# Group 0 in halves, more norms as powers on GpSimd, and shared-expert units moved between transpositions and strips

## The chip, the core and the metric

The kernel runs on one core of one Trainium2 chip. The core has TensorE (PE, with its own track for weight loads), VectorE (DVE), ScalarE (ACT), GpSimd (POOL), SyncE (SP), which issues most transfers, and 16 DMA engines. Each engine works through its own list of instructions in order; between engines an instruction waits on semaphores that count what others have finished. The metric is the device time of one execution in microseconds (us).

## The reference

64 x 64 tokens of 128 features, in 32 tiles of 128 tokens. Two gated layers, each added to the residual stream: an attention without softmax over a context, and a mixture of eight experts with a shared expert.

```
x = x + tanh(g_xattn) * (Q + (tril(K K^T)) Q)     Q = layernorm(x), K = ctx, per block of 64 tokens
f = layernorm(x)
shared   = silu(f @ sw1.T) @ sw2.T                hidden width 512
logits   = f @ gate_w.T                           8 experts
gates    = softmax of the top 2 logits
selected = sum over the 2 experts of gate * (silu(f @ w1[e].T) @ w2[e].T)
x = x + tanh(g_ffn) * (shared + selected)
```

## The kernel before

The 32 tiles are worked in 8 groups of 4. The kernel is written engine by engine, each engine's list in an order laid down by hand; nothing reorders it. It has two phases.

**First phase.** For each group g:
- `statistics1` (DVE) takes mean and variance of the four tiles (BN_STATS, then BN_AGGR).
- `norm1` (POOL) makes 1/sqrt(var + eps) with one power instruction (L448) and shift = -mean * rstd with a multiplication (L449). This is done so for groups 0 to 3 only. `for_power` (DVE, two short instructions) lays out what the power reads.
- `centre_and_scale` (ACT, L551) writes q, the normed tiles.
- `score` (PE, L949 and L953) makes K K^T of the four tiles plus the identity, `mask_scores` (DVE, L699) masks it, `apply_scores` (PE, L963) multiplies it with q, and `residual` (DVE, L707) adds the product to the residual stream `xres` and takes the second statistics.
- `norm2` (POOL) does the second norm for groups 0 and 1. All other norms are made by `norms` (DVE, L684 to L691): thirteen instructions, a root by iteration, once for two groups' second and two later groups' first norms (`pairs_done` counts these).
- `normalise` (ACT, L561) writes n; `transpose_n` (PE, L970) transposes it, `evacuate_nT` (ACT, L566) copies it out, `logit_strips` (PE, L978), `evacuate_strips` (ACT, L571) and `logits` (PE, L984) give the experts' logits.
- `choose` (DVE, L722 to L739) finds the top two experts, `positions` (PE, L992 to L995) and `place` (DVE) give each token its row in the experts' buffer, and POOL scatters the tiles there, one indirect transfer for each tile and expert (L494). Behind each second scatter stands `pause`, a memset of a scratch tile (L500), for groups 0 to 6.

The shared expert's work is cut into 64 units (`shared_units`): even ones are a product of 128 x 128 weights with 512 columns (L1015), whose result ACT takes through silu to sT (L580); odd ones are four accumulating products for one tile (L1023). They fill PE's list between the other work: UNTIL says up to which unit each step goes. A step s of PE's list is the loop `for s in range(GROUPS)`: transposition, strips, logits and positions of group s, score and product of later groups, and 6 or 7 units. Before that loop stand scores of groups 0 to 2, products of groups 0 and 1 and `keep_warm`, products of zeros (L1030).

**Second phase.** From 101.5 us on PE runs the experts on blocks of 128 gathered rows (L1083, L1109, L1132), ACT and POOL scale and scatter the results, and SP loads and stores. It waits for the tables that DVE makes from the positions, for the scattered rows and for the end of PE's first list.

Of the kernel before, what the change touches and what calls it, by code (L numbers as in the profile page):

```python
# [5 lines left out]
def flamingo_gated_moe(nc, xP, ctxT, g_both, sw1T, sw2T, w1T, w2T, gateT, outP):  # L6
# [66 lines left out]
    LAST = GROUPS - 1  # L73

# [36 lines left out]
    with stack:  # L111
# [196 lines left out]


# [8 lines left out]
        def units_of(step):  # L318
            return range(UNTIL[step - 1] if step else 0, UNTIL[step])
# [104 lines left out]
        def _(pool):  # L424
# [21 lines left out]
            def norm(slot_kind, done):  # L446
                slot, kind = slot_kind
                chained(pool.tensor_tensor(rstd[:, slot, kind], var_eps[:, slot, kind], minus_half[:, :], ALU.pow))  # L448
                pool.tensor_tensor(shift[:, slot, kind], neg_mean[:, slot, kind], rstd[:, slot, kind], ALU.mult).then_inc(done, 1)  # L449

            def norm1(g):
                pool.wait_ge(stats1_done, g + 1)
                norm(first(g), shift1_done)

            def norm2(g):
                pool.wait_ge(stats2_done, g + 1)
                norm(second(g), shift2_done)
# [78 lines left out]
        def _(act):  # L536
# [6 lines left out]
            def centre_and_scale(g):  # L543
                slot, kind = first(g)
                if g < GROUPS // 2:
                    act.wait_ge(shift1_done, g + 1)
                else:
                    act.wait_ge(pairs_done, g // 2 - 1)
                at_least(act, attn_psum, g - 1)
                for t in range(G):  # L550
                    act.activation(q[:, g % 2, t * D:(t + 1) * D], xres[:, tile(g, t)], ACT.Identity,  # L551
                                   bias=shift[:, slot, kind, t:t + 1], scale=rstd[:, slot, kind, t:t + 1]).then_inc(q_done, 1)

            def normalise(g):
                slot, kind = second(g)
                if g < 2:
                    act.wait_ge(shift2_done, g + 1)
                else:
                    act.wait_ge(pairs_done, g // 2)
                for t in range(G):  # L560
                    act.activation(n[:, g * G + t, 0:D], xres[:, tile(g, t)], ACT.Identity,  # L561
                                   bias=shift[:, slot, kind, t:t + 1], scale=rstd[:, slot, kind, t:t + 1]).then_inc(n_done, 1)
# [23 lines left out]
            centre_and_scale(0)  # L586
# [5 lines left out]
            centre_and_scale(1)  # L592
            normalise(0)
            centre_and_scale(2)
            for s in range(GROUPS):
# [3 lines left out]
                if s % 2 == 0:  # L599
                    if s == 0:  # L600
                        normalise(1)
# [3 lines left out]
                    if s > 0 and in_range(s + 1):  # L605
                        normalise(s + 1)
                else:
# [5 lines left out]
                after_units(some[4:])  # L613
# [39 lines left out]
        def _(dve):  # L653
# [7 lines left out]
            def mean_variance(g, slot_kind, which, part_done):  # L661
                slot, kind = slot_kind
                for t in range(G):
                    dve.bn_stats(stats[:, which, g % 2, t, :], xres[:, tile(g, t)]).then_inc(part_done, 1)  # L664
                dve.wait_ge(part_done, G * (2 * g + 1))
                for t in range(G):
                    dve.bn_aggr(mv[:, slot, kind, t, :], stats[:, which, g % 2, t, :]).then_inc(part_done, 1)
                dve.wait_ge(part_done, G * (2 * g + 2))

            def for_power(slot_kind):  # L670
                slot, kind = slot_kind
                dve.tensor_scalar(neg_mean[:, slot, kind], mv[:, slot, kind, :, 0], -1.0, None, ALU.mult)
                return dve.tensor_scalar(var_eps[:, slot, kind], mv[:, slot, kind, :, 1], EPS, None, ALU.add)

            def statistics1(g):
                dve.wait_ge(x_in[load_of[g]], 16)
                mean_variance(g, first(g), 0, stats1_part)

# [15 lines left out]
            def mask_scores(g):  # L694
                if g == 0:
                    dve.wait_ge(consts_ready, 1)
                at_least(dve, attn_psum, g - 1)
# [5 lines left out]
            def residual(g):  # L703
                if g == 0:
                    dve.wait_ge(tanh_done, 1)
                dve.wait_ge(attn_psum, g + 1)
                dve.scalar_tensor_tensor(out=xres[:, group(g)], in0=ps_q[:, :], scalar=tanh_g[:, 0:1],  # L707
                                         in1=xres[:, group(g)], op0=ALU.mult, op1=ALU.add).then_inc(x1_done, 1)
                dve.wait_ge(x1_done, g + 1)
                mean_variance(g, second(g), 1, stats2_part)  # L710
# [498 lines left out]
```

## Time and profile before

| | us |
|---|---|
| median of 3 runs | 272.92 |
| lowest and highest | 270.57 and 274.36 |
| the profiled execution's own time | 271.99 |
| span of the profiled execution | 270.2 |
| PE busy in the span | 238.8 |
| DVE, ACT, POOL busy in the span | 117.2, 131.2, 161.8 |

The time is a little longer than the span, by what lies around the program's own instructions. A busy share is a mean over two phases: in the second one PE is busy without a gap for most of the time, in the first one it waits in places. PE's records are modelled at their ends, so a wait that starts on PE can show as idle time on the engine that needs PE's answer.

### The profile page before, as it was taken

Reading aid. Unit: us, or ns where it says so; the run is one execution under the profiler, and the core shown is the slowest. Engines: PE = TensorE matmul, PEld = TensorE weight load, DVE = VectorE, ACT = ScalarE, POOL = GpSimd, SP = SyncE. Lnnn points to the kernel's source line nnn. Section 1 sums busy time; section 2 is a strip of 40 time slices with the busy share of each in tenths; the row PEclk is TensorE's granted clock in tenths of the full one; section 3 lists DMA queues with packets and bytes.
Section 4 is the critical chain, followed back from the end, with each engine's and each line's share of the span. In section 5 each row is a group of like instructions: output and inputs, shape, how many; then the busy total and the mean of one; then the engine's idle time right before and its main releaser. Section 6 shows DMA issues by size and latency. Waiting matters only on the chain.

```text
span 270.2 us, 5980 instructions
## 1 busy us (share of the span) xinstructions
PE 238.8 (88%) x1686; PEld 202.6 (75%) x1686; DVE 117.2 (43%) x532; ACT 131.2 (49%) x302; POOL 161.8 (60%) x213
## 2 busy tenths in 40 slices
PE   8989889398859979999469699999999999999983
PEld 4746566176736658988358579999999999999953
DVE  3779949547662336708732033321112222227413
ACT  1576375147615543434143244455655555555650
POOL 4666878785870865266755756775555545546540
PEclk9999999779977999999959979999999999999999
DMA  5994111111645311365335645556767777789944
GB/s 165 336 426 166 55 58 46 55 44 41 204 100 146 123 44 44 85 160 146 117 108 134 148 139 151 148 141 184 211 200 207 220 207 215 218 241 381 306 157 155
DMA packets 30175, 43.47 MB, mean 161 GB/s; under 512 B 5200, under 2 KB 16208, under 8 KB 29888
## 3 DMA queue, kind: packets, MB, share of 16 engines
q1 hardware_dynamic: 25248, 33.13, 42.0%
q0 software_dynamic: 4320, 9.41, 9.9%
q10 hardware_dynamic: 576, 0.54, 0.6%
q8 instruction: 15, 0.25, 0.4%
q14 instruction: 16, 0.13, 0.2%
HBM read 30.45 MB, written 12.62 MB: 159 GB/s over the span
## 4 chain that ended last, share of the span: by engine, by line
PE 73%; issue 7%; DVE 7%; ACT 5%; another core or an unknown queue 4%; DMA 2%; POOL 1%; POOLq 0%; DVEq 0%; SPq 0%; ACTq 0%
PE bank L1132 23%; PE bank L1109 23%; PE bank L1023 8%; PE bank L1015 7%; PE bank L1083 3%; PE bank L1030 2%; ACT n L561 2%; DVE stats L664 2%; PE bank L953 2%; PE bank L963 1%; PE bank L978 1%; ACT q L551 1%; DMA nT<-y_rows 1%; DMA y_rows<-y,dest 1%
## 5 line engine op out<-in xcount | busy, mean ns | idle before, releaser
L521 POOL DMA_INDIRECT y_rows<-y,dest x71 | 69.9, 984 | 60.0 <-ACT y L632 50.3
L1132 PE MATMUL bank<-w,hT 128*128 x568 | 76.7, 280 | 6.3 <-issue 5.9
L494 POOL DMA_INDIRECT expert_rows<-n,slot x64 | 62.8, 981 | 30.6 <-issue 17.2
L1132 PEld LDWEIGHTS bank<-w,hT 128*128 128x128 f32 x568 | 72.3, 195 | 10.9 <-issue 9.4
L1109 PE MATMUL bank<-xT,w_ring 128*128 128x128 f32 (+1 forms) x432 | 76.6, 315 | 3.3 <-ACT hT L626 3.3
L1109 PEld LDWEIGHTS bank<-xT,w_ring 128*128 128x128 f32 x432 | 60.9, 195 | 5.6 <-issue 3.4
L626 ACT ACTIVATE hT<-bank 128x512 f32<-128x512 f32 x71 | 42.3, 596 | 32.9 <-PE bank L1109 15.7
L894 DVE COPY xT<-bank 128x512 f32<-128x512 f32 (+2 forms) x19 | 12.5, 655 | 94.7 <-PE bank L1083 53.1
L632 ACT ACTIVATE y<-bank,gate 128x128 f32<-128x128 f32 x71 | 26.1, 367 | 41.5 <-PE bank L1132 26.9
L1023 PEld LDWEIGHTS bank<-sw,sT 128*128 128x128 f32 x224 | 31.4, 207 | 9.3 <-issue 9.2
L1023 PE MATMUL bank<-sw,sT 128*128 128x128 f32 x224 | 32.3, 291 | 0.0
L1015 PE MATMUL bank<-nT,sw 128*128 128x512 f32 x56 | 31.4, 649 | 0.0
L580 ACT ACTIVATE sT<-bank 128x512 f32<-128x512 f32 x28 | 16.5, 593 | 22.3 <-PE bank L1015 13.7
L561 ACT ACTIVATE n<-xres,shift,rstd 128x128 f32<-128x128 f32 x32 | 13.1, 482 | 4.7 <-POOL shift L449 3.2
L664 DVE BATCH_NORM_STATS2 stats<-xres 128x6 f32<-128x128 f32 x64 | 13.9, 280 | 3.2 <-DMA xres<-in_xP 2.9
L551 ACT ACTIVATE q<-xres,shift,rstd 128x128 f32<-128x128 f32 x32 | 13.1, 480 | 3.6 <-POOL shift L449 3.6
L500 POOL MEMSET spacer<- 128x400 f32 x31 | 14.0, 450 | 0.0
L1083 PE MATMUL bank<-ident,x_ring 128*128 128x128 f32 x71 | 10.9, 273 | 0.0
L978 PE MATMUL bank<-nT,gT 128*32 128x128 f32 x64 | 3.6, 301 | 8.2 <-ACT nT L566 6.2
L1015 PEld LDWEIGHTS bank<-nT,sw 128*128 128x128 f32 x56 | 9.6, 212 | 1.6 <-issue 1.1
L911 DVE TENSOR_TENSOR xres<-xres,nT 128x512 f32<-128x512 f32 x7 | 4.8, 699 | 11.2 <-DMA nT<-y_rows 11.1
L1030 PE MATMUL bank<-warm 128*128 128x512 bf16 x28 | 8.6, 451 | 1.3 <-DVE warm L848 1.3
(148 smaller groups left out, 221.0 us busy)
## 6 DMA issues: line engine op xcount, KB each, us to landing
w_ring<-in_w1T SPq DMA_DIRECT2D x54, 256.0 KB
x_ring<-expert_rows SPq DMA_DIRECT2D x71, 72.5 KB
w<-in_w2T SPq DMA_DIRECT2D x2, 1024.0 KB, 12.3
kT<-y_rows SPq DMA_DIRECT2D x8, 256.0 KB
out<-xres SPq DMA_DIRECT2D x8, 256.0 KB
nT<-y_rows SPq DMA_DIRECT2D x7, 256.0 KB, 2.9
xres<-in_xP SPq DMA_DIRECT2D x3, 512.0 KB, 6.5
kT<-in_ctxT SPq DMA_DIRECT2D x3, 512.0 KB, 7.0
```

The lines of the kernel that those rows point to most:

```text
L494: pool.indirect_dma_start(out=x_dram[:, :], out_offset=bass.IndirectOffsetOnAxis(ap=slot[:, i, k:k + 1], axis=0), in_=n[:, i, :], in_offse ...
L521: pool.indirect_dma_start(out=y_dram[:, :], out_offset=bass.IndirectOffsetOnAxis(ap=dest[:, b:b + 1], axis=0), in_=y[:, j], in_offset=None ...
L561: act.activation(n[:, g * G + t, 0:D], xres[:, tile(g, t)], ACT.Identity, bias=shift[:, slot, kind, t:t + 1], scale=rstd[:, slot, kind, t: ...
L580: act.activation(sT[:, g % 2, j // 2], ps_sup[i % 2][:, :], ACT.Silu).then_inc(sT_done, 1)
L626: act.activation(hT[:, b % H_SLOTS], ps_up(b)[:, :], ACT.Silu).then_inc(hT_done, 1)
L632: act.activation(y[:, b % Y_RING], ps_y(b), ACT.Copy, scale=gate[:, b:b + 1]).then_inc(y_done, 1)
L664: dve.bn_stats(stats[:, which, g % 2, t, :], xres[:, tile(g, t)]).then_inc(part_done, 1)
L1015: pe.matmul(ps_sup[i % 2][:, :], sw1[:, j // 2 * P:(j // 2 + 1) * P], nT[:, group(g)], start=True, stop=True).then_inc(sup_psum, 1)
L1023: last = pe.matmul(ps_so[g - 1][:, cols], sT[:, (g - 1) % 2, c, cols], sw2[:, c * D:(c + 1) * D], start=(c == 0), stop=(c == HC - 1))
L1083: last = pe.transpose(ps_x[:, i * P:(i + 1) * P], x_ring[:, j, 0:D], ident[:, :])
L1109: last = pe.matmul(ps_up(b)[:, j * width:(j + 1) * width], w1_ring[:, w % W_RING, c * P:(c + 1) * P], xT[:, s % X_SETS, i * P:i * P + widt ...
L1132: last = pe.matmul(ps_y(b), hidden(b, c), w2[:, ds(at + c * D, D)], start=(c == 0), stop=(c == HC - 1))
```

## The change

- **Halves.** Group 0 goes in halves of two tiles through statistics, first norm, q, product with the scores, residual, second norm and normalising. The product's second half goes to another PSUM bank (`ps_attn`). Semaphore counts are shifted by one for it (`count_of`).
- **Order of the head.** ACT does the tanh of the gates first. PE goes scores 0, product 0, score 1, transposition 0, score 2, strips 0; product, q and residual of group 1 follow behind the strips or logits of group 0. The zero products are 8, 6, 8 and 3 instead of 8, 8, 3, 5 and 4.
- **Powers.** The first norms of groups 0 to 5 and the second norms of groups 0 to 3 are powers on POOL (7 and 5 instructions pairs with the halves); `norms` on DVE runs from step 3 on only. Five of the powers stand among the scatters of group 0, the block constants behind them. The pauses among the scatters of groups 0 to 3 are gone.
- **Units.** In each step one shared unit stands between transposition and strips, and the score of group s + 3 stands behind the strips. Step 1 takes its units in the order 9, 11, 8, 10, 13, 12.

ScalarE's list from its first activation on, before (q: first norm applied; n: second norm applied; nT, strips: copies out of PSUM; sT: silu of a shared unit):

```order
L551 ACTIVATE q<-xres,shift,rstd 128x128 x4
L588 ACTIVATE tanh_g<-tanh_g 128x2
L590 ACTIVATE half_g<-tanh_g 128x1
L551 ACTIVATE q<-xres,shift,rstd 128x128 x4
L561 ACTIVATE n<-xres,shift,rstd 128x128 x4
L551 ACTIVATE q<-xres,shift,rstd 128x128 x4
L566 ACTIVATE nT<-bank 128x512
L571 ACTIVATE strips<-bank 128x128
L561 ACTIVATE n<-xres,shift,rstd 128x128 x4
```

and ScalarE's list from the same place on in the change:

```order
L613 ACTIVATE tanh_g<-tanh_g 128x2
L615 ACTIVATE half_g<-tanh_g 128x1
L576 ACTIVATE q<-xres,shift,rstd 128x128 x4
L587 ACTIVATE n<-xres,shift,rstd 128x128 x4
L592 ACTIVATE nT<-bank 128x512
L597 ACTIVATE strips<-bank 128x128
L576 ACTIVATE q<-xres,shift,rstd 128x128 x4
L606 ACTIVATE sT<-bank 128x512 x2
L576 ACTIVATE q<-xres,shift,rstd 128x128 x4
L606 ACTIVATE sT<-bank 128x512 x2
L587 ACTIVATE n<-xres,shift,rstd 128x128 x4
```

q of groups 1 and 2, which stood ahead of nT of group 0, now stand behind its strips; n of group 1 stands behind both.

TensorE's list of step 2 before, up to its positions (scores L949 and L953, product L963, up and down units L1015 and L1023):

```order
L970 MATMUL bank<-ident,n 128x128 x4
L949 MATMUL bank<-ident 128x512
L953 MATMUL bank<-kT 128x128 x4
L978 MATMUL bank<-nT,gT 32x128 x4
L963 MATMUL bank<-q,scores 128x128 x4
L984 MATMUL bank<-ident,strips 128x128
L1015 MATMUL bank<-nT,sw 128x512
L1023 MATMUL bank<-sw,sT 128x128 x4
L1015 MATMUL bank<-nT,sw 128x512
L992 MATMUL bank<-tally,before 128x32
```

and TensorE's list of the same step in the change:

```order
L1042 MATMUL bank<-ident,n 128x128 x4
L1087 MATMUL bank<-nT,sw 128x512
L1050 MATMUL bank<-nT,gT 32x128 x4
L1018 MATMUL bank<-ident 128x512
L1022 MATMUL bank<-kT 128x128 x4
L1056 MATMUL bank<-ident,strips 128x128
L1033 MATMUL bank<-q,scores 128x128 x4
L1095 MATMUL bank<-sw,sT 128x128 x4
L1087 MATMUL bank<-nT,sw 128x512
L1064 MATMUL bank<-tally,before 128x32
```

A unit has taken the score's place behind the transposition, and the score stands behind the strips.

The core of the diff:

```diff
+    POWERS1, POWERS2 = 6, 4
...
+        def tiles_of(g, half):
+            return range(G) if half is None else range(half * G // 2, (half + 1) * G // 2)
+
+        def ps_attn(half):
+            return ps_so[1] if half == 1 else ps_q
+
+        def count_of(g, half=None):
+            return half + 1 if half is not None else g + 2 if g >= 0 else 0
...
+            units = range(UNTIL[step - 1] if step else 0, UNTIL[step])
+            return [9, 11, 8, 10, 13, 12] if step == 1 else list(units)
...
-            norm1(0)
+            norm1(0, 0)
+            norm1(0, 1)
+            routing_constants()
+            norm2(0, 0)
+            norm2(0, 1)
             norm1(1)
-            routing_constants()
-            norm2(0)
             norm1(2)
             norm2(1)
-            norm1(3)
-            block_constants()
             for g in range(GROUPS):
                 pool.wait_ge(slots_done, g + 1)
                 for i, (t, k) in enumerate([(t, k) for t in range(G) for k in range(K if g < GB else 1)]):
                     scatter_x(g, t, k)
-                    if i % 2 == 1 and g < GROUPS - 1:
+                    if (g, i) == (0, 0):
+                        norm1(3)
+                    if (g, i) == (0, 1):
+                        norm2(2)
+                    if (g, i) == (0, 3):
+                        norm1(4)
+                    if (g, i) == (0, 5):
+                        norm2(3)
+                        norm1(5)
+                    if i % 2 == 1 and GB <= g < GROUPS - 1:
                         pause()
+                if g == 0:
+                    block_constants()
...
-            centre_and_scale(0)
             act.wait_ge(g_in, 16)
             act.activation(tanh_g[:, :], tanh_g[:, :], ACT.Tanh).then_inc(tanh_done, 1)
...
+                if s == 0:
+                    centre_and_scale(1)
+                    after_units(some[:4])
+                    centre_and_scale(2)
+                    after_units(some[4:])
+                    normalise(1)
+                elif s == 1:
+                    after_units(some[:3])
+                    centre_and_scale(3)
+                    after_units(some[3:4])
+                    normalise(2)
+                    after_units(some[4:])
+                    centre_and_scale(4)
+                elif s == 2:
+                    after_units(some[:4])
+                    normalise(3)
+                    centre_and_scale(5)
+                    after_units(some[4:])
...
-            statistics1(0)
-            for_power(first(0)).then_inc(stats1_done, 1)
-            statistics1(1)
-            for_power(first(1)).then_inc(stats1_done, 1)
+            statistics1(0, 0)
+            statistics1(0, 1)
             mask_scores(0)
+            raw_statistics1(1)
+            residual(0, 0)
+            residual(0, 1)
+            end_statistics1(1)
             mask_scores(1)
-            residual(0)
-            for_power(second(0)).then_inc(stats2_done, 1)
             statistics1(2)
...
+                if s == 0:
+                    choose(0)
+                    residual(1)
+                    place(0)
+                    statistics1(3)
+                    mask_scores(3)
+                    residual(2)
+                elif s == 1:
+                    choose(1)
+                    statistics1(4)
+                    place(1)
+                    mask_scores(4)
+                    residual(3)
+                    statistics1(5)
...
             keep_warm(8)
             score(0)
+            keep_warm(6)
+            apply_scores(0)
+            score(1)
             keep_warm(8)
-            score(1)
-            apply_scores(0)
-            keep_warm(3)
+            transpose_n(0)
+            score(2)
+            logit_strips(0)
+            some = units_of(0)
+            shared_units(some[:2])
+            logits(0)
+            shared_units(some[2:4])
             apply_scores(1)
-            score(2)
-            keep_warm(5)
-            for s in range(GROUPS):
+            shared_units(some[4:6])
+            positions(0)
+            shared_units(some[6:])
+            score(3)
+            apply_scores(2)
+            some = units_of(1)
+            shared_units(some[:1])
+            transpose_n(1)
+            shared_units(some[1:2])
+            logit_strips(1)
+            shared_units(some[2:3])
+            logits(1)
+            apply_scores(3)
+            shared_units(some[3:4])
+            score(4)
+            shared_units(some[4:5])
+            positions(1)
+            shared_units(some[5:])
+            for s in range(2, GROUPS):
                 some = units_of(s)
                 if s % 2 == 1 and in_range(s + 2):
                     apply_scores(s + 2)
                 transpose_n(s)
-                if s == 0:
-                    keep_warm(4)
-                elif in_range(s + 3):
+                shared_units(some[:1])
+                logit_strips(s)
+                used = 1
+                if in_range(s + 3):
                     score(s + 3)
                 else:
-                    shared_units(some[:1])
-                logit_strips(s)
...
```

## Rows read from the trace of the kernel before

**Rows 1.** The page, part 1: busy time, share of the span and instructions of each engine.

```profile
PE 238.8 (88%) x1686; PEld 202.6 (75%) x1686; DVE 117.2 (43%) x532; ACT 131.2 (49%) x302; POOL 161.8 (60%) x213
```

**Rows 2.** Stretches of steps 2, 3, 5, 6: length, busy (instructions), clock, DMA, GB/s.

```profile
core 0: us, PE busy (x) PEld busy (x) DVE busy (x) ACT busy (x) POOL busy (x), PEclk, DMA share, GB/s
34.80:45.20 10.40, 9.83 (x74) 7.49 (x75) 5.94 (x33) 7.32 (x18) 8.35 (x11) 1.00 0.17 53
45.20:61.40 16.20, 11.22 (x59) 7.24 (x59) 8.67 (x53) 5.24 (x12) 12.60 (x17) 0.79 0.15 50
...
71.90:86.30 14.40, 10.46 (x57) 7.65 (x55) 6.20 (x37) 5.37 (x11) 7.10 (x9) 0.76 0.44 105
86.30:93.30 7.00, 6.60 (x51) 4.61 (x50) 3.10 (x22) 4.39 (x10) 4.45 (x6) 1.00 0.48 155
```

**Rows 3.** The same view, the two stretches of low clock.

```profile
50.20:57.00 6.80, 5.08 (x20) 3.02 (x21) 5.77 (x38) 1.47 (x3) 5.38 (x7) 0.53 0.17 55
...
77.50:84.20 6.70, 5.32 (x19) 4.29 (x20) 2.55 (x20) 2.27 (x6) 2.51 (x4) 0.53 0.57 128
```

**Rows 4.** Transfers by issue: size, us from issue to landing.

```profile
tanh_g<-in_g_both ACTq DMA_DIRECT2D x1, 1.0 KB, 4.3
```

**Rows 5.** Timeline, 4 to 20 us: start, us, engine, line, operation, tiles, count, [idle before].

```profile
4.53 0.87 DVE L664 BATCH_NORM_STATS2 stats<-xres 128x6 f32<-128x128 f32 x4 [2.90 <-DMA xres<-in_xP]
5.44 0.38 DVE L667 BATCH_NORM_AGGREGATE mv<-stats 128x2 f32<-128x6 f32 x4
...
6.18 1.05 POOL L448 TENSOR_TENSOR rstd<-var_eps,minus_half 128x4 f32<-128x4 f32 x1 [2.02 <-DVE var_eps L673]
...
7.31 0.20 POOL L449 TENSOR_TENSOR shift<-neg_mean,rstd 128x4 f32<-128x4 f32 x1
...
8.90 0.20 POOL L460 MEMSET before<- 128x128 bf16 x1
...
11.60 0.10 POOL L475 MEMSET unused<- 128x1 f32 x1
...
14.38 1.65 ACT L561 ACTIVATE n<-xres,shift,rstd 128x128 f32<-128x128 f32 x4 [3.18 <-POOL shift L449]
...
15.93 1.63 ACT L551 ACTIVATE q<-xres,shift,rstd 128x128 f32<-128x128 f32 x4
...
17.47 0.57 ACT L566 ACTIVATE nT<-bank 128x512 f32<-128x512 f32 x1
...
18.77 1.05 PE L953 MATMUL bank<-kT 128*128 128x128 f32 x8
...
19.66 0.27 PE L984 MATMUL bank<-ident,strips 128*128 128x128 f32 x1
```

**Rows 6.** Timeline, 25 to 46 us, PE and one row of DVE.

```profile
25.26 0.60 PE L970 MATMUL bank<-ident,n 128*128 128x128 f32 x4
...
27.95 1.02 PE L1015 MATMUL bank<-nT,sw 128*128 128x512 f32 x2
28.81 1.05 PE L1023 MATMUL bank<-sw,sT 128*128 128x128 f32 x8
...
32.65 0.17 DVE L691 SCALAR_TENSOR_TENSOR shift<-mv,rstd 128x16 f32<-128x16 f32 x1
...
34.76 0.19 PE L992 MATMUL bank<-tally,before 128*128 128x32 bf16 x1 [1.40 <-DVE tally L739]
...
34.87 0.63 PE L970 MATMUL bank<-ident,n 128*128 128x128 f32 x4
...
37.06 0.43 PE L978 MATMUL bank<-nT,gT 128*32 128x128 f32 x8 [0.36 <-issue]
...
45.24 0.60 PE L970 MATMUL bank<-ident,n 128*128 128x128 f32 x4
```

**Rows 7.** Timeline of ACT, 49 to 55 us.

```profile
50.56 0.60 ACT L566 ACTIVATE nT<-bank 128x512 f32<-128x512 f32 x1 [3.06 <-remote]
```

**Rows 8.** Timeline of POOL, 40 to 47 us.

```profile
41.60 0.96 POOL L494 DMA_INDIRECT expert_rows<-n,slot  x1 [0.30 <-issue]
...
43.28 0.96 POOL L494 DMA_INDIRECT expert_rows<-n,slot  x1 [0.28 <-issue]
```

More of the change, by code:

```diff
@@ L444, in _, with norm, norm1, norm2 @@
             pool.memset(unused[:, 0:1], 0.0).then_inc(consts_ready, 1)
-            def norm(slot_kind, done):
+            def norm(slot_kind, tiles, done):
                 slot, kind = slot_kind
[L448 to L457, printed above, removed]
+                t = slice(tiles[0], tiles[-1] + 1)
+                chained(pool.tensor_tensor(rstd[:, slot, kind, t], var_eps[:, slot, kind, t], minus_half[:, t], ALU.pow))
+                pool.tensor_tensor(shift[:, slot, kind, t], neg_mean[:, slot, kind, t], rstd[:, slot, kind, t], ALU.mult)\
+                    .then_inc(done, 1)
+            def norm1(g, half=None):
+                pool.wait_ge(stats1_done, count_of(g, half))
+                norm(first(g), tiles_of(g, half), shift1_done)
+            def norm2(g, half=None):
+                pool.wait_ge(stats2_done, count_of(g, half))
+                norm(second(g), tiles_of(g, half), shift2_done)
             def routing_constants():
@@ L659, in chained, with raw_statistics, aggregate @@
                 dve.wait_ge(route, step[0])
-            def mean_variance(g, slot_kind, which, part_done):
+            def raw_statistics(g, half, which, part_done):
+                for t in tiles_of(g, half):
+                    dve.bn_stats(stats[:, which, g % 2, t, :], xres[:, tile(g, t)]).then_inc(part_done, 1)
+            def aggregate(g, half, slot_kind, which, part_done):
                 slot, kind = slot_kind
[L663 to L666, printed above, removed]
+                tiles = tiles_of(g, half)
+                earlier = 2 * (G * g + tiles[0])
+                dve.wait_ge(part_done, earlier + len(tiles))
+                for t in tiles:
@@ L681, in norms, with end_statistics1, statistics1 @@
+            def end_statistics1(g, half=None):
+                aggregate(g, half, first(g), 0, stats1_part)
+                if g < POWERS1:
+                    for_power(g, half, first(g)).then_inc(stats1_done, 1)
+            def statistics1(g, half=None):
+                raw_statistics1(g, half)
+                end_statistics1(g, half)
             def norms(slots, kinds):
@@ L701, in mask_scores, with residual @@
                                   mask[:, :].unsqueeze(1).to_broadcast([P, G, P]), ALU.mult).then_inc(scores_done, 1)
-            def residual(g):
+            def residual(g, half=None):
                 if g == 0:
                     dve.wait_ge(tanh_done, 1)
[L706 to L710, printed above, removed]
+                tiles = tiles_of(g, half)
+                here = slice(tiles[0] * D, (tiles[-1] + 1) * D)
+                cols = slice(g * GW + here.start, g * GW + here.stop)
+                dve.wait_ge(attn_psum, count_of(g, half))
+                dve.scalar_tensor_tensor(out=xres[:, cols], in0=ps_attn(half)[:, here], scalar=tanh_g[:, 0:1],
+                                         in1=xres[:, cols], op0=ALU.mult, op1=ALU.add).then_inc(x1_done, 1)
+                dve.wait_ge(x1_done, count_of(g, half))
+                raw_statistics(g, half, 1, stats2_part)
+                aggregate(g, half, second(g), 1, stats2_part)
+                if g < POWERS2:
+                    for_power(g, half, second(g)).then_inc(stats2_done, 1)
             def add_shared(g):
@@ L958, in apply_scores @@
                 pe.wait_ge(scores_done, g + 1)
-                at_least(pe, x1_done, g)
-                for t in range(G):
-                    pe.wait_ge(q_done, G * g + t + 1)
-                    cols = slice(t * P, (t + 1) * P)
-                    last = pe.matmul(ps_q[:, cols], scores[:, g % 2, cols], q[:, g % 2, cols], start=True, stop=True)
-                last.then_inc(attn_psum, 1)
+                at_least(pe, x1_done, count_of(g - 1))
+                for half in (0, 1) if g == 0 else (None,):
+                    for t in tiles_of(g, half):
+                        pe.wait_ge(q_done, G * g + t + 1)
+                        cols = slice(t * P, (t + 1) * P)
+                        last = pe.matmul(ps_attn(half)[:, cols], scores[:, g % 2, cols], q[:, g % 2, cols], start=True, stop=True)
+                    last.then_inc(attn_psum, 1)
             def transpose_n(g):
@@ L968, in transpose_n @@
                 for t in range(G):
+                    if g == 0 and t == G // 2:
+                        keep_warm(3)
                     pe.wait_ge(n_done, G * g + t + 1)
```

92 lines of the change are left out of this document (41 added, 51 removed).

## The prediction

> **What bounds the kernel now.** I read the busy line of the page first, then the stages one by one, then the order of time in the first 40 us, then the rows of the long stages. TensorE is busy in 88% of the span [rows 1], so on the whole it is the bound. What a change of the first phase can win is the time in which TensorE waits there, because the expert phase behind it stays as it is and begins when TensorE has worked off the first phase's list. The steps of that phase are not alike [rows 2]: step 2 takes 10.40 us and holds 9.83 us of TensorE's work, step 6 takes 7.00 us and holds 6.60, but step 3 takes 16.20 us and step 5 takes 14.40 us with hardly more to do. These two lose about 6 us each. Their loss is odd: the transposition of step 3 stands at 45.24 [rows 6], and ScalarE begins to copy it out at 50.56, after 3.06 us of idling for which no releaser is found [rows 7]. TensorE's answers come late there, and behind the idle time the granted clock is 0.53, the lower level of 1.2 GHz for nearly all of it, for 6.80 and 6.70 us [rows 3].
>
> **The head: the first group in halves.** Before, the statistics of four tiles take 0.87 us and their aggregation 0.38 us, and POOL starts the power at 6.18, 1.65 us after 4.53 [rows 5]. Two tiles take half of 0.87 and of 0.38 less, so the power starts at 5.55. A power of two columns instead of four has no row. It is at most 1.05 us, the four-column power, and at least 0.20 us, the four-column multiplication on the same engine [rows 5]. If 0.20 us is what an instruction costs before its elements, half of the rest is left: 0.20 + 0.85/2 = 0.62 us. I take that, as the two instructions have the same operands' shapes, and keep 1.05 us as the dear end (0.4 us later for every half). The first factor and shift are there at 5.55 + 0.62 + 0.08 + 0.20 = 6.45. ScalarE now does the two small gate operations first; their transfer, issued at about 1.7, takes 4.3 us [rows 4], and with 0.4 us for both ScalarE is free at about 6.5, so it does not hold the group up. From there I followed the first group's chain with the durations of rows 5 and the halves of them:
> - q of the second half ends at 8.3 and its product at 8.95; the two half residuals with their statistics end at 9.9 and 11.3 on VectorE, which does them in turn.
> - POOL's constants (from 8.90 to 11.70 before, 2.8 us) now stand ahead of both second norms and end at 10.25, so the norms end at 11.2 and 12.3.
> - Normalising ends at 13.2 instead of 14.38 + 1.65 = 16.03, and the copy to nT starts at 13.6 at once, where q of group 2 stood ahead of it before and pushed it to 17.47. It ends at 14.2 instead of 18.04.
> - With the score of group 2 (1.05 us and a start of 0.2) and the strips between, the logits end at 16.45 instead of 19.93: **3.5 us ahead**, or 2.1 us if a half power costs the whole 1.05 us.
>
> The zero products (6, 8 and 3) stand in waits of this chain that are longer than they are, so I cost them at nothing; their cover is the wait for the halves.
>
> **What pays for it.** Group 1 goes from the front to the back: its q ran on ScalarE before normalising, now it follows the strips of group 0 (15.7 to 17.3). Its product, its residual and its norm follow at 18.15, 20.8 and 22.2, so normalising of group 1 ends at 23.9 and its transposition at 24.2 instead of 25.86 [rows 6]: 1.7 us ahead. Then TensorE's product of group 3 waits: its q has the strips, a copy and its own 1.65 us on ScalarE to go through and ends at 28.65; TensorE is there at 26.55 and loses about 1.5 us.
>
> **Powers on POOL.** Step 1 loses VectorE's chain for four norms, thirteen instructions that end at 32.82. Its worth is what waited behind it: 1.40 us of TensorE's idle time before the positions of step 1 [rows 6]. This goes. Against it VectorE does twelve short copies more, of 0.1 us, beside other work. POOL does five more norms of 1.05 + 0.08 + 0.20 = 1.3 us among the scatters of group 0 and drops 16 pauses of 0.42 us [rows 8]: 6.5 against 6.7 us, even. What is queued behind POOL's new waits is the last six scatters of group 0 and all that follow; by the even sum they end as before, and TensorE asks for the experts' rows only when its first phase is worked off, at about 101 us. That slack is their cover; without it each late scatter costs its 1.3 us. So the transposition of step 2 ends at 33.7 instead of 34.87 + 0.63 = 35.50 [rows 6], **1.8 us ahead**, or 0.3 us with the dear power.
>
> **A shared unit between transposition and strips.** In step 2 ScalarE has q of group 4 (1.65 us) ahead of the copy to nT. The copy ends at 36.1 and the strips at 36.65, against 37.06 + 0.43 = 37.49 [rows 6]. TensorE has one unit of 0.86 us as cover where it had a score of 1.26 us, and the score comes behind the strips: ahead 0.84 us, but 0.4 us of work behind. In step 3 the product waits for q of group 5, which now stands behind normalising, and the transposition begins at about 45.15 against 45.24. **The lead is gone**: ScalarE has about 7 us of copies, norms and q in a step, all in one another's way. With the dear power step 3 begins 1.2 us late. In step 4 the shorter cover costs 0.4 us; in step 6 a unit now covers a wait for the strips' copy of the same size. Sum: 271.99 us of the profiled execution - 0.1 + 0.4 - 0.4, about **271.8**; from dependencies alone 270.0 (the lead of 1.8 us kept) to 273.4. The profiled execution lies 0.9 us below the median of the three runs and inside their spread.
>
> **The rivals.**
> - *Another late stretch.* POOL scatters through both long steps. Now groups 1 to 3 scatter without pauses: the next starts 0.96 + 0.30 us later, where behind a pause it was 1.68 us [rows 8]. If dense scattering is what delays TensorE's answers, the stretch from 41 to 72 us gets worse and one more step is lost: 16.20 - 10.40 = 5.8 us or 14.40 - 7.00 - 0.9 (one unit more) = 6.5 us [rows 2]. Time: 278, slower. It decides once a third long step shows. For it: place and rate. Against it: step 2 ran among scatters at the old rate and lost only 10.40 - 9.83 = 0.57 us, and the powers spread out those of group 0. The Trainium skill (SBUF — State Buffer, section "Who interferes with whom") says that a DMA never contends with a compute engine and that TensorE waits on nobody. By that rule this case falls and 271.8 stays; the rows show late answers and no cause, so it keeps a chance.
> - *The long steps shrink.* With a unit in the wait TensorE idles less and the clock stays up. 5.08 and 5.32 us of work were done at the lower level [rows 3]; half of that comes back, 5.2 us: 266.6. For it: the low clock stands right behind the idle time in both. Against it: the cover is one unit of 0.86 us in a wait of over 4 us, and the late answers come first. The Trainium skill (TensorE: Matmul & The Clock Gate, section "Part 1: The HAM clock gate") says that the low clock is the default state and activity releases it; the rows agree.
> - *The lead is kept.* If q of groups 4 and 5 fits into ScalarE's gaps, 1.8 to 3.5 us stay: about 269.
> - *The halves do nothing*, as a half power costs a whole one: 273.2, inside the range.
>
> **Chances and numbers.** A measurement of this kernel can tell about 2% (5.4 us) from no change. The forecast, no real change, 270 to 274: 0.50. The lead kept: 0.12. The long steps shrink, 263 to 268: 0.20. Another late stretch, 275 to 281: 0.18. Faster by over 2% (under 267.5) takes nearly all of the third case and a little of the lead: 0.21. Slower by over 2% (over 278.4) takes more than half of the last, and a little for a long step moved into the expert phase: 0.14. Within 2%: 0.65. The range leaves out about a tenth on each side: 265.5 to 278.5.
>
> **What would show it.** Logits of group 0 at 16 to 18 us, not 20; a power of two columns of about 0.6 us; the transposition of step 2 at 33 to 35 us, that of step 3 within 1 us of 45. Wrong would be: no long step in the first phase (then the late answers hang on something that this change removes), or three of them; a lead of over 3 us at step 3, which would mean that ScalarE's order does not pace steps 1 to 3; or TensorE waiting for rows of the experts behind the first phase, which would make the scatters the bound.

## The result: 1.4% slower, and the loss is one stretch in steps 3 and 4

The changed kernel takes **275.85 us** (median of 10 runs, 274.21 to 278.07), the kernel before 272.75 us in its 10 runs beside it (270.57 to 275.18): ratio 1.0136, 95% interval 1.009 to 1.0182. The forecast was 271.8, no real change; the time lies inside the range, on the slow side, but the interval leaves no change out. The profiled execution has a span of 274.7 us against 270.2. (Ratios here are made from the runs of a kernel that lie near its fastest, so they can differ from those of the medians.)

The busy line of the page, against [rows 1]:

```profile
PE 239.6 (87%) x1683; PEld 203.9 (74%) x1683; DVE 116.9 (43%) x532; ACT 131.8 (48%) x302; POOL 162.1 (59%) x209
```

No engine has more than 1 us more to do than before; the loss is waiting. The steps of the changed kernel, in windows (us, busy time and instructions of each engine, granted clock, DMA share, GB/s); they answer to [rows 2]:

```profile
core 0: us, PE busy (x) PEld busy (x) DVE busy (x) ACT busy (x) POOL busy (x), PEclk, DMA share, GB/s
32.90:44.30 11.40, 10.00 (x73) 7.63 (x72) 10.31 (x60) 8.15 (x19) 8.42 (x16) 1.00 0.08 29
44.30:60.30 16.00, 8.80 (x60) 5.69 (x58) 7.34 (x44) 3.22 (x8) 12.06 (x15) 0.88 0.29 84
60.30:81.10 20.80, 13.46 (x71) 10.53 (x71) 8.61 (x44) 7.60 (x19) 11.62 (x13) 0.68 0.34 98
81.10:89.80 8.70, 8.23 (x56) 5.73 (x57) 6.63 (x41) 6.09 (x14) 4.42 (x6) 1.00 0.56 125
89.80:97.30 7.50, 6.73 (x49) 4.59 (x48) 2.38 (x18) 4.67 (x10) 5.16 (x7) 1.00 0.56 178
...
56.40:73.40 17.00, 7.86 (x39) 6.58 (x39) 4.60 (x29) 7.13 (x17) 10.44 (x11) 0.50 0.17 55
```

and step 4 of the kernel before, which the prediction did not show:

```profile
61.40:71.90 10.50, 9.51 (x76) 7.63 (x75) 8.16 (x43) 7.26 (x19) 7.18 (x9) 1.00 0.46 134
```

Step 3 is as long as before (16.0 against 16.2). Step 5 has lost its late stretch (8.7 against 14.4), but step 4, which had none, takes 20.8 instead of 10.5. The five steps take 64.4 us against 58.5; the change had started them 1.9 us ahead, so step 7 begins 4.0 us late, and the span ends 4.5 us late. The lower clock now lasts 17 us in one piece, where [rows 3] has 6.8 and 6.7.

The stretch itself, in the timeline of the changed kernel (start, length, engine, line, operation, tiles, [idle before and its releaser]):

```profile
46.15 0.96 POOL L507 DMA_INDIRECT expert_rows<-n,slot  x1 [0.30 <-issue]
47.42 0.96 POOL L507 DMA_INDIRECT expert_rows<-n,slot  x1 [0.30 <-issue]
...
52.93 0.18 PE L1064 MATMUL bank<-tally,before 128*128 128x32 bf16 x1
...
53.03 1.10 PE L1087 MATMUL bank<-nT,sw 128*128 128x512 f32 x2
59.10 0.69 ACT L609 ACTIVATE kT<-bank,tanh_g 128x512 f32<-128x512 f32 x1 [7.22 <-remote]
60.31 1.53 PE L1042 MATMUL bank<-ident,n 128*128 128x128 f32 x4 [6.17 <-issue]
...
67.61 0.17 DVE L811 COPY count_early<-bank 128x8 f32<-128x8 f32 x1 [15.25 <-remote]
67.65 0.60 ACT L606 ACTIVATE sT<-bank 128x512 f32<-128x512 f32 x1 [4.31 <-remote]
68.14 0.59 ACT L592 ACTIVATE nT<-bank 128x512 f32<-128x512 f32 x1
68.79 0.65 PE L1050 MATMUL bank<-nT,gT 128*32 128x128 f32 x8 [5.23 <-ACT nT L592]
```

TensorE computes the positions of group 3 at 52.9; VectorE, which waits for nothing else, goes on at 67.61, more than 14 us later. The unit behind them (53.03) and the transposition of step 4 (60.31) reach ScalarE at 67.65 and by 68.14. Three results, on which TensorE began to work at 52.9, 53.0 and 60.3, are taken up within 0.53 us: this looks like notices of finished work that came late and in a bunch. This is the sign of [rows 7], three times as long.

The trace's record of semaphore updates narrows it down. The update that tells of these positions stands at 67.58, 14.40 us behind the end that the profile models for them (53.18); the updates on record by VectorE, ScalarE and GpSimd in the first phase all stand at the end of one of their instructions, at most 0.5 us behind it. Nor are the transfers backed up: the DMA engines are 17% busy in this stretch, and each of the 14 scatters from 47.42 to 63.86 starts its last packet 1.88 to 1.94 us after its own start. So among the engines it is TensorE's answers alone that are late. As its ends are modelled, the trace can't tell whether its work ended late or only the notice of it.

Meanwhile GpSimd sends scatters 1.27 us apart without a gap, from 44.85 to 65 us, where every second one stood 1.68 us behind the last before [rows 8].

### The profile page after: what moved, and what is told of

It is laid out like the page before. It is cut to its first block, busy times and chain, and to the rows that moved or that the text cites. A ratio compares the mean times of both kernels' runs of the same rounds, so it can differ in the third digit from the quotient of the medians.

```text
span 274.7 us, 5964 instructions
## 1 busy us (share of the span) xinstructions
PE 239.6 (87%) x1683; PEld 203.9 (74%) x1683; DVE 116.9 (43%) x532; ACT 131.8 (48%) x302; POOL 162.1 (59%) x209
## 4 chain that ended last, share of the span: by engine, by line
PE 74%; another core or an unknown queue 8%; ACT 6%; issue 5%; DVE 2%; POOL 2%; DMA 1%; ACTq 0%; DVEq 0%
PE bank L1220 24%; PE bank L1197 23%; PE bank L1087 7%; PE bank L1095 7%; PE bank L1171 3%; PE bank L1033 2%; ACT n L587 2%; PE bank L1022 2%; PE bank L1259 1%; ACT q L576 1%; DMA xres<-in_xP 1%; PE bank L1050 1%; POOL rstd L460 1%; ACT sT L691 1%
## 5 line engine op out<-in xcount | busy, mean ns | idle before, releaser
L1220 PE MATMUL bank<-w,hT 128*128 x568 | 78.5, 284 | 10.1 <-issue 6.2
L1220 PEld LDWEIGHTS bank<-w,hT 128*128 128x128 f32 x568 | 74.3, 200 | 13.7 <-issue 12.1
L963 DVE COPY xT<-bank 128x512 f32<-128x512 f32 (+2 forms) x19 | 12.5, 656 | 96.7 <-PE bank L1171 49.9
L1095 PEld LDWEIGHTS bank<-sw,sT 128*128 128x128 f32 x224 | 29.1, 197 | 7.9 <-issue 7.8
L1095 PE MATMUL bank<-sw,sT 128*128 128x128 f32 x224 | 30.9, 282 | 1.0 <-issue 1.0
L606 ACT ACTIVATE sT<-bank 128x512 f32<-128x512 f32 x28 | 16.5, 592 | 29.4 <-PE bank L1087 16.2
L1087 PE MATMUL bank<-nT,sw 128*128 128x512 f32 x56 | 29.4, 608 | 0.0
L460 POOL TENSOR_TENSOR rstd<-var_eps,minus_half 128x4 f32<-128x4 f32 (+1 forms) x12 | 11.0, 919 | 9.6 <-DVE var_eps L720 9.3
L1042 PE MATMUL bank<-ident,n 128*128 128x128 f32 x32 | 7.7, 315 | 8.7 <-issue 6.2
L1042 PEld LDWEIGHTS bank<-ident,n 128*128 128x128 f32 x32 | 4.3, 146 | 13.1 <-issue 10.4
L1033 PEld LDWEIGHTS bank<-q,scores 128*128 128x128 f32 x64 | 9.4, 208 | 3.5 <-issue 2.5
L1033 PE MATMUL bank<-q,scores 128*128 128x128 f32 x64 | 10.8, 309 | 1.0 <-ACT q L576 1.0
```

Source lines behind the costliest of these rows:

```text
L606: act.activation(sT[:, g % 2, j // 2], ps_sup[i % 2][:, :], ACT.Silu).then_inc(sT_done, 1)
L1033: last = pe.matmul(ps_attn(half)[:, cols], scores[:, g % 2, cols], q[:, g % 2, cols], start=True, stop=True)
L1087: pe.matmul(ps_sup[i % 2][:, :], sw1[:, j // 2 * P:(j // 2 + 1) * P], nT[:, group(g)], start=True, stop=True).then_inc(sup_psum, 1)
L1095: last = pe.matmul(ps_so[g - 1][:, cols], sT[:, (g - 1) % 2, c, cols], sw2[:, c * D:(c + 1) * D], start=(c == 0), stop=(c == HC - 1))
L1220: last = pe.matmul(ps_y(b), hidden(b, c), w2[:, ds(at + c * D, D)], start=(c == 0), stop=(c == HC - 1))
```

## The experiments

Theory 1: scatters that follow one another closely delay TensorE's answers, and the pauses that the change took out were what held this down. Its rivals: 2, the padding rows, now sent in the middle; 3, the new order of the lists; 4 (later), the time of the norms on GpSimd. Each set ran on one chip. The kernel before took 272.47, 282.20, 271.60, 282.07 and 281.47 us beside sets 1 to 5, so kernels are best compared inside a set. The change itself ran only beside the first measurement (the kernel before at 272.75) and in set 3, so where set 1 is compared with its 275.85, that is a comparison across sets. The one trace of the kernel before is of a run of 271.99 us; none was taken where it needs 282.

### Set 1: pauses, padding, spacing

**Pauses back.** `if i % 2 == 1 and GB <= g < GROUPS - 1` becomes `if i % 2 == 1 and g < GROUPS - 1`.

> The change, with the pauses back behind every second scatter of groups 0 to 3. Theory 1 (scatters without pauses make TensorE's answers late): the scatters from 45 us on are 1.48 us apart on the mean instead of 1.27, the two waits of 7 and 8 us in step 3 and 4 become shorter, and the time is 269 to 273 us, 3 us or more under the change's 275.9. Theory 2 (the block of padding rows, now sent at 44.7 us among the scatters instead of at 23.9 us ahead of them, makes them late): no difference to the change, 275 to 277. Theory 3 (the new order of TensorE's and ScalarE's lists makes them late): 275 to 277 as well.

Measured 273.14 us (ratio to before 1.015, 1.0101 to 1.0199; medians 0.2% apart). By the medians that is 2.7 us below the change, just above what theory 1 said; by the ratio it is as far behind the kernel before as the change is (1.0136), so the gain on the change is not shown beyond doubt. In the trace the stretch of 20.8 us is gone, but the late steps are now three, 4, 5 and 6:

```profile
53.80:69.90 16.10, 9.92 (x72) 7.51 (x71) 8.43 (x43) 5.47 (x13) 12.91 (x18) 1.00 0.37 117
69.90:84.10 14.20, 11.23 (x55) 7.76 (x56) 7.45 (x41) 6.29 (x14) 11.57 (x15) 0.76 0.18 51
84.10:95.70 11.60, 8.28 (x48) 5.59 (x48) 2.37 (x18) 4.78 (x10) 8.09 (x11) 0.87 0.58 141
```

TensorE's positions of group 7 come at 101.1, against 102.6 in the change and 99.6 before: with its pauses back, the change's first phase still ends later than that of the kernel before.

**The kernel before without its pauses in groups 0 to 3.** The opposite edit.

> The kernel before, with the pauses of groups 0 to 3 taken out and nothing else. Theory 1: slower than before by about what the change lost or more, 275 to 279 us, with the late stretch of step 3 longer than 16.2 us. Theories 2 and 3: as before, 272 to 273.5 us.

280.09 us, ratio 1.0358 (1.0266 to 1.0449), a little more than forecast. The window of its step 3:

```profile
45.80:70.10 24.30, 12.36 (x61) 8.06 (x59) 9.41 (x56) 5.20 (x12) 9.02 (x10) 0.72 0.09 31
```

24.3 us where [rows 2] has 16.2, from the pauses alone. Neither the padding nor an order was touched, so theories 2 and 3 are not needed for a loss of this kind.

**Padding early.** `block_constants()` moves from behind group 0's scatters to ahead of `norm1(1)`.

> The change, with the block constants and thereby the transfer of the padding rows ahead of norm 1 of group 1, in GpSimd's idle time of 15.2 to 20.8 us. Theory 2: the late answers go back to what they were, 270 to 273 us. Theory 1: no gain, since the scatters then follow one another even earlier without a pause: 275 to 278. Theory 3: 275 to 277.

283.48 us, 1.0471 (1.0374 to 1.0568): 7.6 us worse than the change, and worse than any theory said. I had misplaced it by one norm, so that the first scatter also comes 1.1 us late; but step 3 takes 27 us (45.4 to 72.7). Theory 2, which wanted 270 to 273, falls. In the change the constants kept GpSimd from scattering for 4 us between groups 0 and 1, and this seems to have acted as a pause.

**A pause behind every scatter** of groups 0 to 6: the condition becomes `if g < GROUPS - 1`.

> The change, with a pause behind every scatter of groups 0 to 6, so that scatters are 1.69 us apart. Theory 1: fewer late answers than before had, 264 to 270 us, unless the scatters of group 3 then end so late that the experts wait for their rows. Theories 2 and 3: 275 to 277, or more if the experts' rows are late.

272.19 us, 1.0057 (1.0006 to 1.0108), 3.7 us below the change and above what I expected. Yet the late steps are gone: step 3 takes 9.1 us, step 4 10.2, and TensorE's positions of group 7 come at 84.8 instead of 102.6. With the change's order of lists there is no long step any more, so theory 3 falls too. Nearly 18 us are won there, and most of it is lost behind: TensorE waits 3.90 us for the experts' rows at 90.8, and up to 6.79 us at a time between 112 and 160 us, where GpSimd sends rows of the experts and of y in turn without a pause.

### Set 2: the same pauses in both kernels, and in the expert phase

**The kernel before with a pause behind every scatter** of groups 0 to 6, nothing else.

> The kernel before, with a pause behind every scatter of groups 0 to 6 and nothing else. Theory 1 (spacing of the scatters alone decides on the late answers): the two long steps vanish as they did in the change with the same pauses; step 3 takes 9 to 10 us instead of 16.2, and TensorE's first phase ends at 88 to 92 us instead of 101.5. GpSimd has no norms between the scatters here, so the rows of groups 0 to 3 are out at 79 us and TensorE doesn't wait for them. Where most of the gain is given back among the scatters of the expert phase: 268 to 272 us. If the change's order of work is what got rid of the long steps: no gain, 272 to 274.

265.73 us against 282.20 of the kernel before, 0.9422 (0.9365 to 0.9478), better than forecast. Its steps 2 to 6:

```profile
34.70:44.70 10.00, 9.45 (x73) 7.52 (x75) 6.54 (x38) 7.90 (x19) 8.33 (x13) 1.00 0.15 48
44.70:53.30 8.60, 8.55 (x59) 5.96 (x59) 7.84 (x49) 4.73 (x11) 7.21 (x11) 1.00 0.13 43
53.30:64.40 11.10, 9.61 (x74) 7.58 (x74) 9.71 (x44) 7.46 (x19) 9.15 (x15) 1.00 0.42 128
64.40:71.90 7.50, 7.50 (x58) 5.63 (x58) 6.30 (x37) 4.80 (x12) 6.39 (x9) 1.00 0.19 63
71.90:78.90 7.00, 6.60 (x51) 4.61 (x48) 3.03 (x22) 4.60 (x11) 5.88 (x10) 1.00 0.14 45
```

One edit of a condition takes step 3 from 16.2 to 8.6 and step 5 from 14.4 to 7.5, with a full clock in all: what the spacing of transfers had cost, and the order of the change had no part in it.

**The change with the same pauses, and its block constants in idle time** (between `norm1(2)` and `norm2(1)`).

> The change with a pause behind every scatter, and the block constants in GpSimd's idle time of 15.2 to 20.8 us. The scatters of groups 0 to 3 end 4 us earlier than with the pauses alone, so TensorE's wait of 3.9 us for the experts' rows at 87 us goes. If that wait is what cost the lead: 268 us. If the lead is lost among the dense scatters of 110 to 162 us whenever it comes there: 271 to 272, as with the pauses alone.

269.08 us, 0.9568 (0.9514 to 0.9623): the wait for rows is gone, but it is 3.35 us *slower* than the kernel before with the same pauses. With the late answers of the first phase out of the way the rest of the change loses. TensorE's positions of group 7 come at the same time in both (84.44 and 84.37), so nothing is left of the head's lead, and the loss lies behind the first phase: the last scatter of group 3 starts 4 us later (82.0 against 77.9), the first rows of y follow 4 us later (109.4 against 105.3), and the last of the later rows too (157.2 against 153.6).

**Pauses in the expert phase too**, behind each of 16 scatters of y and 16 of rows.

> As the run before, and pauses also behind each of the first 32 scatters of the expert phase, in which rows of y and of the experts take turns. Theory 1: no late answers there either, TensorE's idle time of some 19 us between 112 and 160 us shrinks to what the later rows of the experts cost, which are out at 164 us instead of 160: 258 to 268 us. If the late answers of the expert phase have another cause: 271 us or more.

269.56 us, between the two forecasts. Hardly any late answers there any more (two waits of 0.98 and 2.09 us, right behind the unpaced scatters of group 7), but TensorE then waits 11.99 us for the later rows at 168.4. The time is the same: one loss in place of another.

**Half a pause**: `spacer[:, :200]`.

> As the run before the last, with pauses of 200 columns in place of 400, so that scatters stand about 1.52 us apart instead of 1.69. If late answers begin at a spacing between these: long steps come back, 271 to 274 us. If not: as that run or 1 us better, since the rows are out earlier.

270.50 us. Scatters 1.52 us apart; late steps come back, smaller: step 4 takes 14.3 us and step 5 13.0, where the full pause has 10.1 and 8.4. The whole is 1.4 us behind the full pause by the medians, but the runs of the two overlap.

### Set 3: what GpSimd's time is worth

**The kernel before with both sorts of pauses.**

> The kernel before, with a pause behind every scatter of groups 0 to 6 and behind each of the first 32 scatters of the expert phase. Theory 1: no late answers in either phase. The later rows of the experts are out at 158 us (16 pairs of 3.38 us from 103), 5 us earlier than in the changed kernel with the same pauses, so that TensorE waits about 6 us for them instead of 12: 258 to 263 us. If GpSimd as a whole is the bound: no better than the pauses of the first phase alone.

266.86 us, 0.9817 (0.9759 to 0.9875), above the forecast. The later rows are out at 160, not 158, and TensorE waits for them twice as long as I said:

```profile
165.06 0.45 PE L1086 MATMUL bank<-ident,x_ring 128*128 128x128 f32 x1 [12.61 <-DMA x_ring<-expert_rows]
```

**Five spare norms among the scatters of group 0**, on the kernel before with the pauses of the first phase:

```diff
+                    if g == 0:
+                        for _ in range((1, 1, 0, 1, 0, 2, 0, 0)[i]):
+                            spare_norm()
```

> The kernel before with a pause behind every scatter of groups 0 to 6, and five norms more on GpSimd among the scatters of group 0, whose results nobody uses (6.5 us at the place of the change's five). If GpSimd's time there is what the change pays for (theory 4): 3 to 6 us slower than without them. If the norms are covered, as the prediction said: no difference.

271.98 us; its base had run in the other set, so it was repeated below.

**One pause for each pair** of the first 16 in the expert phase (`pause()` behind `scatter_x(g, t, 1)`).

> The kernel before, with a pause behind every scatter of groups 0 to 6 and one behind each pair (y, expert rows) of the first 16 in the expert phase. The later rows are out at 150 us, in time; scatters stand 1.26 and 1.69 us apart, as in the first phase before, so some late answers stay: 258 to 264 us, better than two pauses a pair if the wait for rows is the larger loss.

**261.11 us, 0.962 (0.9573 to 0.9667)**, the lowest time of all. Rows are out at 151.8, in time; TensorE still loses 3.90, 1.87 and 1.77 us in waits of this kind. The kernel with the pauses of the first phase alone did not run in this set, so what the pause behind a pair adds to them is not measured.

**The change once more.**

> The change itself, beside the others on one chip. Theory 1: slower than before by 1 to 3%, and slower than all kernels with a pause behind every scatter, by 6 us or more.

275.95 us, 1.0187 (1.0128 to 1.0246), slower than before as expected. Its trace has the long stretch again: step 4 takes 20.9 us. Of the paced kernels of this set the one with spare norms is only 4.0 us faster, not 6.

### Set 4: what was open

**The base once more** (pauses of the first phase, kernel before).

> The kernel before with a pause behind every scatter of groups 0 to 6, once more, as the base for the three others on one chip: about 266 us.

265.13 us.

**Spare norms on the same chip.**

> The same with the five spare norms on GpSimd among the scatters of group 0. Theory 4 (GpSimd's time is paid for): 4 to 6 us slower than the run before it. Covered norms: the same time.

273.33 us, **8.2 us slower**, more than the norms' own 6.5. GpSimd is a queue without slack here:

```profile
90.62 0.99 PE L1091 MATMUL bank<-ident,x_ring 128*128 128x128 f32 x2 [5.11 <-DMA x_ring<-expert_rows]
```

TensorE waits 5.1 us for the first rows, and the later ones are out at 160.3 instead of 153.4. Theory 4 holds for the paced kernel.

**The pauses of a group in one lump** behind its last scatter.

> The base, but the pauses of a group stand together behind its last scatter (8 or 4 of them), so that GpSimd does the same work and the rows are out no later, with the scatters of a group 1.27 us apart. If the spacing from one scatter to the next decides: long steps come back, 270 us or more. If the mean rate decides: as the base.

275.44 us, 10.3 more than the base, with the same work on GpSimd. Its steps 3 and 4:

```profile
45.80:61.10 15.30, 11.00 (x60) 7.49 (x59) 7.95 (x48) 5.20 (x12) 12.17 (x18) 0.78 0.13 44
61.10:77.10 16.00, 11.30 (x76) 8.93 (x74) 8.81 (x43) 6.35 (x16) 12.86 (x18) 0.89 0.38 109
```

How close the scatters of a group follow one another decides, not their mean rate over a group.

**Four later scatters ahead of y, all paced.**

> The base with pauses behind group 7 too, four of the later scatters ahead of the first y and the other twelve in turn with y, a pause behind each, so that no two scatters of the first 96 stand less than 1.69 us apart. The later rows are out at 151 to 153 us, about when TensorE asks for them (152.5 in the run with mixed pauses). Theory 1: no late answers and no wait of over 2 us: 253 to 259 us. If y waits too long for its turn: 262 or more.

268.45 us, a miss; one of its five runs took 1322 us, which nothing here explains. Between 100 and 120 us TensorE is busy without a gap, and it waits only 0.49 us for the rows at 161. From 120 to 160 it waits 8.7 us in pieces of up to 2.5, mostly for ScalarE, while GpSimd falls behind with y; and from 160 on, where y is sent in pairs again with GpSimd behind:

```profile
160.00:190.00 30.00, 24.09 (x119) 20.54 (x119) 2.92 (x12) 9.68 (x25) 22.71 (x30) 0.74 0.52 152
```

### Set 5: rows of y, and the best kernel again

**A pause behind y too**, up to the last twelve.

> The run with spread scatters, with a pause behind every scatter of y too, up to the last twelve. If rows of y without pauses make the answers late as rows of the experts do: the loss of 160 to 190 us goes (TensorE busy 34 of 40 us there and at a mean clock of 0.79), 258 to 262 us. If the loss there came from the ring of y alone, with GpSimd behind: the same as before or worse, 268 us or more.

265.62 us, 0.9443 (0.9406 to 0.948), above the forecast, but the loss at 160 to 190 is gone, so rows of y delay answers as rows of the experts do:

```profile
160.00:190.00 30.00, 28.88 (x244) 27.98 (x243) 6.28 (x24) 17.19 (x44) 25.00 (x37) 1.00 0.70 205
```

It is still no winner:

```profile
237.20 2.04 PE L1113 MATMUL bank<-xT,w_ring 128*128 128x128 f32 x8 [7.09 <-issue]
```

This wait, from 230.1 on, is no late answer: the unpaced scatters begin only behind it, at 237.68. SyncE's list has a wait for scattered y ahead of the next load of weights. It lasts 11.8 us here and 0.6 in the run below, and the load that TensorE needs is issued only at 231.99 and lands at 237.11. Pacing y has its own price.

**The best kernel again.**

> The kernel before with a pause behind every scatter of groups 0 to 6 and one behind each of the 16 pairs of the expert phase, once more: about 261 us; it should be the fastest of all if pacing y costs more than it gives.

264.58 us, 0.9411 (0.9367 to 0.9455): not 261, and 1 us ahead of the run before it by the medians, though their runs overlap.

## Why the prediction was wrong, step by step

The head, in the timeline of the changed kernel:

```profile
5.50 0.72 POOL L460 TENSOR_TENSOR rstd<-var_eps,minus_half 128x2 f32<-128x2 f32 x1 [1.33 <-DVE var_eps L720]
...
13.56 0.60 ACT L592 ACTIVATE nT<-bank 128x512 f32<-128x512 f32 x1 [0.42 <-PE bank L1042]
15.88 0.27 PE L1056 MATMUL bank<-ident,strips 128*128 128x128 f32 x1
22.79 1.39 PE L1042 MATMUL bank<-ident,n 128*128 128x128 f32 x4
27.65 1.55 PE L1033 MATMUL bank<-q,scores 128*128 128x128 f32 x8 [1.05 <-ACT q L576]
32.91 0.60 PE L1042 MATMUL bank<-ident,n 128*128 128x128 f32 x4
44.26 0.60 PE L1042 MATMUL bank<-ident,n 128*128 128x128 f32 x4
```

- **The head and steps 1 and 2: right.** A half power takes 0.72 us (0.62 taken, bounds 0.20 and 1.05), nT starts at 13.56 (13.6), the logits of group 0 end at 16.15 (16.45), the transposition of step 1 at 24.18 (24.2), that of step 2 at 33.51 (33.7). The product of group 3 waits 1.05 us (1.5).
- **"The lead is gone" at step 3: a miss by 0.9 us.** It begins at 44.26, not 45.15, so 1.0 us of lead was left.
- **Steps 4 and 6: two misses.** The sum had step 4 dearer by 0.4 us and step 6 cheaper by 0.4 (its terms add up to 271.9, not 271.8). Step 4 costs 10.3 us more, and step 6 0.5 more. Step 5, of which the sum says nothing, costs 5.7 less.
- **The step that failed: "drops 16 pauses of 0.42 us: 6.5 against 6.7 us, even."** I priced the pauses as GpSimd's time and nothing else. Their worth was the distance between scatters. On the kernel before they are worth 7.6 us (280.09 against 272.47); on the change 2.7 by medians of different sets (275.85 against 273.14), which the ratios do not confirm.
- **The rival "another late stretch" had the cause, and I gave it 0.18.** Its mark, a third long step, did not come: there were two again, the one of step 5 moved into step 4 and merged with that of step 3. Its 278 us was 2 us too much. I held against it that step 2 had run among scatters almost unharmed; but the answers were late in that step already, only not yet waited for. In the kernel before TensorE's semaphore updates lag its modelled ends by 0.5 us at 37.2, 2.1 at 43.9, 4.7 at 50.5 and 5.8 at 52.8: the delay builds up over a run of close scatters. Up to 40 us the changed kernel has norms between them, as I had noted; the close ones begin at 44.85, and TensorE's first wait of this kind stands at 51.9.
- **The rule that I set against this rival did not help.** The Trainium skill (SBUF — State Buffer, section "Who interferes with whom") says that a DMA never contends with a compute engine. It speaks of ports to SBUF; the traces show no slower operand (the copy to nT takes 0.59 us in the late stretch and 0.60 at 13.56), but answers that arrive up to 14 us late while scatters run close together. The runs decide: the spacing of transfers did cost TensorE time here.
- **"The long steps shrink" (266.6): wrong.** The unit between transposition and strips did not keep the clock up: 17 us at the lower level.
- **Norms covered by slack until 101 us: right for the change as it is**, where TensorE never waits for the first rows, but only because the late answers had made TensorE slow. On the kernel before with pauses, five spare norms at the same place cost 8.2 us: the rows are wanted at 85, and the later rows and y queue behind them on the same engine.

So the rest of the change, with its 2 us won at step 2, brings nothing: with its pauses back it is 0.2% slower than before by the medians and 1.5% by the ratio, and it is 3.35 us worse where both kernels are paced. Of the change's loss, the long stretch in steps 3 and 4 is shown to come with close scatters; how the 3.1 us split between the pauses and the norms among the scatters is not shown.

## What to carry to other kernels

A deliberate pause in a queue of transfers is an operation with a purpose: before taking it out, ask what else runs beside it, and price it by a run without it and not by its own length. Where an engine's answers come late with no releaser, look for what another engine issues at that time and how close together. And where one loss is cured, ask which queue is next: here GpSimd's scatters bound the expert phase, so of nearly 18 us won in the change's first phase about 4 us were left at the end.

## What the runs showed of the hardware

- Runs of scatters from GpSimd 1.27 us apart make TensorE's answers up to 14 us late; at 1.52 us the steps among them are still 14.3 and 13.0 us long; at 1.69 us no semaphore update of TensorE among the scatters of groups 0 to 6 is over 0.5 us late, in any of the runs with a pause behind each. Rows of 580 and of 512 bytes both do it. The rows themselves go out in time, and the other engines' updates are not late. Which shared part holds TensorE's answers back was not found, and transfers with fewer or larger rows were not tried.
- The size differs from set to set, for a reason that stays open: the kernel before takes 272 us beside some and 282 beside others, while the kernel with all pauses of the first phase and the spare norms takes 271.98 and 273.33. It isn't the chip alone: sets 1 and 4 ran on a chip of the same number, with 272.47 and 282.07.
